# First steps of a gated cross-attention and expert kernel: loads on own semaphores, constants waited for one by one, clearings and zero fills moved

**Profile.** One profiled execution on the slowest core, in us unless ns is written; L12 is line 12 of the kernel. 1 busy time (PEld: TensorE's weight loads), 2 busy tenths in 40 slices (PEclk: granted clock), 3 DMA queues, 4 the chain that ended last, 5 costly groups with the idle time before them and its releaser, 6 DMA issues. The chain is left out here.

```text
span 593.5 us, 12772 instructions
## 1 busy us (share of the span) xinstructions
PE 483.4 (81%) x3787; PEld 360.7 (61%) x3787; DVE 334.0 (56%) x1455; ACT 307.1 (52%) x764; POOL 217.3 (37%) x210
## 2 busy tenths in 40 slices
PE   0359999999999999984549999999924779888884
PEld 0346778788787877863425777777722456666652
DVE  6223578877787877678423222222213577777872
ACT  1346676656566656531203333333403678888872
POOL 5200114444434444546520000000048888888400
PEclk9998777867677767787558999999975898999997
DMA  5971112222222211140120433443142456666521
GB/s 137 189 165 56 55 56 68 79 72 69 71 67 71 73 54 49 46 120 30 33 70 24 107 107 106 106 106 107 36 119 36 101 98 143 141 142 141 128 88 38
DMA packets 85067, 51.98 MB, mean 88 GB/s; under 512 B 7555, under 2 KB 78886, under 8 KB 85030
## 3 DMA queue, kind: packets, MB, share of 16 engines
q1 hardware_dynamic: 73766, 43.09, 27.0%
q0 software_dynamic: 11264, 8.43, 8.2%
HBM read 26.07 MB, written 16.91 MB: 72 GB/s over the span
## 5 line engine op out<-in xcount | busy, mean ns | idle before, releaser
L666 POOL DMA_INDIRECT s_xs<-slots_y,s_gidx x64 | 98.9, 1545 | 154.4 <-DMA slots_y<-s_ye 135.2
L795 ACT ACTIVATE s_ht<-heads,s_cols 128x512 f32<-128x512 f32 x64 | 44.0, 687 | 85.5 <-PE heads L1036 85.2
L147 ACT ACTIVATE s_xn<-s_xs,s_ln_shift,s_ln_rstd 128x128 f32 (+1 forms) x192 | 77.6, 481 | 16.7 <-DVE s_ln_shift L140 16.6
L99 DVE BATCH_NORM_STATS2 s_ln_stats<-s_xs 128x6 f32 (+1 forms) x256 | 54.7, 279 | 35.3 <-DMA s_xs<-slots_y,s_gidx 20.9
L644 POOL DMA_INDIRECT slots_x<-s_xn,s_sidx x64 | 62.9, 983 | 22.9 <-issue 22.9
L1036 PE MATMUL heads<-s_xet,s_w_sb 128*128 128x512 f32 x128 | 60.6, 618 | 1.7 <-DVE s_xet L1396 1.7
L630 POOL TENSOR_TENSOR s_hs<-s_hs,s_head_w 128x512 f32<-128x512 f32 x16 | 20.3, 1269 | 111.5 <-DVE s_hs L1280 111.5
L1043 PE MATMUL bank<-s_w_sb,s_ht 128*128 128x128 f32 x512 | 59.9, 275 | 0.9 <-DVE s_ye L1405 0.9
L1043 PEld LDWEIGHTS bank<-s_w_sb,s_ht 128*128 128x128 f32 x512 | 58.5, 192 | 1.5 <-issue 1.5
L935 PE MATMUL heads<-s_dec_r,s_dec_l 128*128 128x512 f32 x64 | 52.5, 970 | 0.0
L960 PE MATMUL heads<-s_vaug,s_cw 64*64 64x33 f32 x1024 | 49.3, 267 | 0.1
(11 more groups left out here) (190 smaller groups left out, 946.9 us busy)
## 6 DMA issues: line engine op xcount, KB each, us to landing
slots_x<-s_xe SPq DMA_DIRECT2D x8, 516.0 KB, 11.3
s_xe<-slots_x SPq DMA_DIRECT2D x16, 258.0 KB, 3.1
s_xs<-in_x_dram SPq DMA_DIRECT2D x16, 256.0 KB, 2.9
s_ctxb<-in_ctx_dram SPq DMA_DIRECT2D x16, 256.0 KB, 3.2
s_kpt<-s_kt SPq DMA_DIRECT2D x16, 256.0 KB, 2.4
s_w_sb<-in_L_ffn_w_dram SPq DMA_DIRECT2D x16, 256.0 KB, 3.2
slots_y<-s_ye SPq DMA_DIRECT2D x16, 256.0 KB, 2.3
s_ctxv<-in_ctx_dram SPq DMA_DIRECT2D x16, 256.0 KB, 3.5
```

What stands on the lines that cost most here:

```text
L99: last = dve.bn_stats(self.stats[:, i * GT + t, :], tile(t))
L147: last = act.activation(out(t), tile(t), ACT.Identity, bias=self.shift[:, j:j + 1], scale=self.rstd[:, j:j + 1])
L666: pool.indirect_dma_start(out=xs[:, n * D:(n + 1) * D], out_offset=None, in_=slots_y, in_offset=bass.IndirectOffsetOnAxis(ap=gidx[:, n:n + ...
L795: act.activation(ht[:, s_par, c, :], heads[:, c, :], ACT.Gelu_apprx_tanh, bias=col).then_inc(h_done, 1)
```

**Timings so far.**

| | before |
|---|---|
| time, median of 3 | 593.76 us |
| the profiled execution, and its span | 595.22 us, 593.5 us |
| PE / DVE / ACT / POOL busy | 81% / 56% / 52% / 37% |
| first statistics of a group on DVE | 19.36 us |
| first transpose on PE | 24.00 us |
| first product of decay exponents (L935) | 44.8 us |
| granted TensorE clock, 30-45 / 45-60 / 60-75 us | 1.00 / 0.86 / 0.79 |

**Task.**

```python
x = x + tanh(g_xattn[0]) * mlstm(layernorm(x), ctx, ctx, ...)    # 4 heads of 32, decay gates, running max per row
x = x + tanh(g_ffn[0]) * moe(layernorm(x), wg, w1, b1, w2, b2)   # top 1 of 8 experts, capacity 1024
x = x + tanh(g_xattn[1]) * attn(layernorm(x), ctx, ctx, mask)    # softmax(qp kp^T / sqrt(128) + mask) v
x = x + tanh(g_ffn[1]) * (einsum(layernorm(x), CB) * SCB / 127 + bias)
# mlstm of one head:
log_f = log_sigmoid(fg);  cs = cumsum(log_f)
log_d = where(tri, cs - cs.T + ig.T, neg);  m = max(log_d);  d = exp(log_d - m)
c = q @ k.T / sqrt(dh) * d;  n = max(sum(c), exp(-m));  h = c / (n + eps) @ v
```

**Change tried.** The loads of the first steps get semaphores of their own (`g_in` for the two gate scalars, `gates_in` for the gate weights and biases) and x and ctx of group 1 are issued ahead of the remaining parameters. Pool builds `ident` and `tri` first, and each consumer waits for the count of constants that it needs. DVE clears only `zeros` and `dec_l` ahead of step 0; `dec_r` and `qbd` are cleared at the end of step 0, the head weights are made in step 2. The eight fills of `slots_x` are issued two at a time at the end of SyncE's steps 2 to 5.

```diff
--- before.py
+++ after.py
@@ -314,6 +314,8 @@
         bank += [None] * 4 + [ctx.enter_context(nc.psum_tensor(f"bank{i}", [P, 512], F32)) for i in (6, 7)]
 
 
+        g_in = sem("g_in")
+        gates_in = sem("gates_in")
         par_in = sem("par_in")
         late_in = sem("late_in")
         cleared = sem("cleared")
@@ -429,16 +431,20 @@
         def one_row(v):
             return v.rearrange("(a n) -> a n", a=1)
 
-        CONSTS = 30
+        IDENT_AT, ROWS_AT, TRI_AT, CONSTS = 2, 5, 7, 30
         block = ctx.enter_context(nc.Block())
 
-        setup_loads = [
+        g_loads = [
+            (gx[:, :], one_row(g_xattn).to_broadcast([P, 2])),
+            (gf[:, :], one_row(g_ffn).to_broadcast([P, 2])),
+        ]
+        gates_loads = [
             (kqkv[:, :, 0:NH], igate_kernel.rearrange("(k d) h -> d k h", k=3)),
             (kqkv[:, :, NH:], fgate_kernel.rearrange("(k d) h -> d k h", k=3)),
             (gate_bias[:, 0:NH], one_row(igate_bias).to_broadcast([P, NH])),
             (gate_bias[:, NH:], one_row(fgate_bias).to_broadcast([P, NH])),
-            (gx[:, :], one_row(g_xattn).to_broadcast([P, 2])),
-            (gf[:, :], one_row(g_ffn).to_broadcast([P, 2])),
+        ]
+        setup_loads = [
             (rmsb[:, :], one_row(rms_scale).to_broadcast([P, HD])),
             (pw1_sb[:, :], pw1), (pw2_sb[:, :], pw2), (cb_sb[:, :], CB),
             (rows[0:E * FC, :], b1.rearrange("e (c f) -> (e c) f", f=P)),
@@ -477,19 +483,25 @@
                 sp.dma_start(kpt[:, bass.ds(g * GW, GW)], kt[:, q, :]).then_inc(keys_kept[q], 16)
 
             load_x(0, 0)
+            for dst, src in g_loads:
+                sp.dma_start(dst, src).then_inc(g_in, 16)
+            for dst, src in gates_loads:
+                sp.dma_start(dst, src).then_inc(gates_in, 16)
             load_ctx(0, 0)
-            sp.wait_ge(consts, 1)
+            load_x(1, 1)
+            load_ctx(1, 1)
+            sp.wait_ge(consts, ROWS_AT)
             for dst, src in setup_loads:
                 sp.dma_start(dst, src).then_inc(par_in, 16)
-            load_x(1, 1)
-            load_ctx(1, 1)
             for dst, src in late_loads:
                 sp.dma_start(dst, src).then_inc(late_in, 16)
             sp.wait_ge(cleared, 1)
-            for e in range(E):
+            sp.dma_start(slots_y[N:N + P, :], zeros[:, 0:D]).then_inc(filled, 16)
+
+            def fill(e):
+
                 sp.dma_start(slots_rows[:, e, 0:CAP // P, :],
                              zeros.rearrange("p (t d) -> p t d", d=D + 1)).then_inc(filled, 16)
-            sp.dma_start(slots_y[N:N + P, :], zeros[:, 0:D]).then_inc(filled, 16)
 
             def first_pass(at):
                 ahead, _, here, one, two = at
@@ -501,6 +513,9 @@
                     spread_max(*two)
                 if one:
                     keep_keys(*one)
+                if here and isinstance(here[0], int) and 2 * here[0] < E:
+                    fill(2 * here[0])
+                    fill(2 * here[0] + 1)
 
             over_groups(sp, NG, 5, first_pass)
 
@@ -582,21 +597,24 @@
                 ins.then_inc(consts, 1)
                 pool.wait_ge(consts, done)
 
-            step(pool.memset(rows[:, :], 0.0))
             step(pool.memset(ident[:, :], 0.0))
             step(pool.affine_select(out=ident[:, :], in_=ident[:, :], compare_op=ALU.not_equal, fill=1.0, base=0,
                                     pattern=[[-1, P]], channel_multiplier=1))
+            assert done == IDENT_AT
             step(pool.memset(tri[:, :], 1.0))
             step(pool.affine_select(out=tri[:, :], in_=tri[:, :], compare_op=ALU.is_ge, fill=0.0, base=0,
                                     pattern=[[1, P]], channel_multiplier=-1))
+            step(pool.memset(rows[:, :], 0.0))
+            assert done == ROWS_AT
             step(pool.tensor_copy(tri_b[:, :], tri[:, :]))
             step(pool.memset(tri[0:S, S:P], 0.0))
+            assert done == TRI_AT
             step(pool.memset(cap[:, :], 0.0))
             for b in range(2):
                 half = cap[b * S:(b + 1) * S, :]
                 step(pool.affine_select(out=half, in_=half, compare_op=ALU.is_ge, fill=MASKED, base=0,
                                         pattern=[[1, S]], channel_multiplier=-1))
-            pool.wait_ge(cleared, 4)
+            pool.wait_ge(cleared, 3)
             step(pool.memset(dec_r[0:R, :, :], 1.0))
             for q in range(2):
                 step(pool.affine_select(out=dec_r[0:R, q, :], in_=dec_r[0:R, q, :], compare_op=ALU.is_equal, fill=0.0, base=0,
@@ -673,7 +691,7 @@
 
         @block.scalar
         def _(act):
-            act.wait_ge(par_in, PARAMS)
+            act.wait_ge(g_in, 32)
             act.activation(tx[:, :], gx[:, :], ACT.Tanh).then_inc(act_setup, 1)
             act.activation(tf[:, :], gf[:, :], ACT.Tanh).then_inc(act_setup, 1)
 
@@ -701,6 +719,8 @@
                 ln1.act_apply(act, g, 0, lambda t: xn1[:, t, :], xtile(g))
 
             def queries_by_head(g, half, q):
+                if isinstance(g, int) and g == 0:
+                    act.wait_ge(cleared, 4)
                 for h in range(NH):
                     hp = slice(h * HD, (h + 1) * HD)
                     act.activation(qbd[hp, q, :].rearrange("p (b h i) -> p b h i", b=BG, h=NH)[:, :, h, :],
@@ -782,7 +802,6 @@
                     queries(*zero)
 
             act.preload_act_table_set("natural_log_exp_and_others")
-            act.wait_ge(cleared, 2)
             over_groups(act, NG, 7, first_pass)
 
 
@@ -862,11 +881,11 @@
         @block.tensor
         def _(pe):
 
-            pe.wait_ge(consts, CONSTS)
             def fold_weights():
 
                 pe.wait_ge(qbd_done, NH * NG)
                 pe.wait_ge(xt2_done, NG)
+                pe.wait_ge(dve_setup, 3)
                 pe.transpose(bank[0][:, 0:40], rows[0:40, :], ident[0:40, 0:40]).then_inc(pe_setup, 1)
                 pe.transpose(bank[0][:, 128:256], pw2_sb[:, :], ident[:, :]).then_inc(pe_setup, 1)
                 pe.wait_ge(dve_setup, 8)
@@ -893,6 +912,8 @@
                 last.then_inc(ct_done, 1)
 
             def turn_queries(g, half, q):
+                if isinstance(g, int) and g == 0:
+                    pe.wait_ge(consts, IDENT_AT)
                 pe.wait_ge(ln1.applied[0], g + 1)
                 need(pe, qbd_done, NH * g)
                 for t in range(GT):
@@ -914,6 +935,8 @@
 
             def forget_sums(g, half, q):
 
+                if isinstance(g, int) and g == 0:
+                    pe.wait_ge(consts, TRI_AT)
                 pe.wait_ge(gate_steps, nth(g, 3, 3))
                 pe.matmul(bank[6][:, 64:64 + R], tri[:, :], logf[:, :], start=True, stop=True).then_inc(f_ps, 1)
 
@@ -928,6 +951,8 @@
 
             def decay_exponents(g, half, q):
 
+                if isinstance(g, int) and g == 0:
+                    pe.wait_ge(consts, CONSTS)
                 pe.wait_ge(arow_done, g + 1)
                 hold(pe, m_in[q], half * 32 + 32, consts)
                 need(pe, cw_done, nth(g - 1, 2, 2))
@@ -1158,16 +1183,23 @@
         def _(dve):
 
             dve.memset(zeros, 0.0).then_inc(cleared, 1)
-            dve.memset(qbd, 0.0).then_inc(cleared, 1)
-            dve.memset(dec_r[:, :, :], 0.0).then_inc(cleared, 1)
             dve.memset(dec_l[:, :, :], 0.0).then_inc(cleared, 1)
-            dve.wait_ge(par_in, PARAMS)
-            dve.tensor_tensor(kc[:, :], kqkv[:, 1, :], kqkv[:, 2, :], ALU.add).then_inc(dve_setup, 1)
-            dve.wait_ge(act_setup, 2)
-            dve.tensor_scalar(rmsw[:, :], rmsb[:, :], 1.0, tx[:, 0:1], ALU.add, ALU.mult).then_inc(dve_setup, 1)
-            dve.wait_ge(dve_setup, 2)
-            dve.tensor_copy(head_w[:, :].rearrange("p (h d) -> p h d", h=NH),
-                            rmsw[:, :].unsqueeze(1).to_broadcast([P, NH, HD])).then_inc(dve_setup, 1)
+
+            def clear_and_sum():
+
+                dve.wait_ge(gates_in, 16 * len(gates_loads))
+                dve.tensor_tensor(kc[:, :], kqkv[:, 1, :], kqkv[:, 2, :], ALU.add).then_inc(dve_setup, 1)
+                dve.memset(dec_r[:, :, :], 0.0).then_inc(cleared, 1)
+                dve.memset(qbd, 0.0).then_inc(cleared, 1)
+
+            def head_weights():
+
+                dve.wait_ge(par_in, PARAMS)
+                dve.wait_ge(act_setup, 2)
+                dve.tensor_scalar(rmsw[:, :], rmsb[:, :], 1.0, tx[:, 0:1], ALU.add, ALU.mult).then_inc(dve_setup, 1)
+                dve.wait_ge(dve_setup, 2)
+                dve.tensor_copy(head_w[:, :].rearrange("p (h d) -> p h d", h=NH),
+                                rmsw[:, :].unsqueeze(1).to_broadcast([P, NH, HD])).then_inc(dve_setup, 1)
 
             def fold_weights():
 
@@ -1227,6 +1259,8 @@
                 dve.tensor_tensor(am[:, q, :], gates[:, 0, :], bank[6][:, 64:64 + R], ALU.subtract).then_inc(a_done, 1)
 
             def running_max(g, half, q):
+                if isinstance(g, int) and g == 0:
+                    dve.wait_ge(consts, CONSTS)
```

(5 more changed lines are left out.)

**Estimate beforehand.** The prediction took the kernel as bound by waits at the start, later by TensorE. Of 14 us (earlier start) plus 5.5 us (x wait) about 13 survive: 593.8 - 13 = 580.8 us, range 576.5 to 586.5.

**Outcome.** New time over old: 0.9693, so faster.

The kernel after takes 577.09 us (median of four runs, 571.6 to 577.73) against 593.93 us before (four runs, 592.67 to 596.03). The ratio is 0.9693, with a 95% interval of 0.9627 to 0.9758, which is 18.2 us less. A second comparison with the unchanged kernel after gave 577.42 us (576.82 to 577.69) against 594.49 us, ratio 0.9708 (0.9689 to 0.9726), which is 17.4 us less. The profiled execution of the kernel after took 577.31 us, with a span of 575.5 us against 593.5 us. Two runs of one later kernel (582.21 and 583.43 us, the one with the clearings in front) lie more than 1.5% above its fastest, count as slow and are left out where times are compared.

A forecast was written before the change was run, and what follows sets the result against it.

The forecast's parts named there:

- The earlier start: First steps: group 0 needs only its x tile, gate scalars and table load; first transpose near 10 us, some 14 us earlier.
- The 5.5 us wait for x goes: Step 2 on DVE: the 5.5 us wait for group 2's x tile goes, as its load now precedes the fills.
- The fills come back as a queue: Group 0's row of maxima follows about 4.6 MB of DMA; near 175 GB/s it lands at about 29 us, not 42.
- 14 + 5.5 us: Opening: 14 us from the earlier start plus 5.5 us from the x wait, of which about 13 us survive.
- The clearings hold the queries by head and the statistics of group 1: DVE after the first shift: clearing qbd (3.47 us) and dec_r there holds both by about 2 us.
- The later fills fit under PE's work: Later steps: fills of 1 MB in a step of about 13 us are hidden under PE's work.
- The way to the other side: Steps 2 to 5 each wait behind two fills, 22 us against 19.5 won: 596 us; chance of slower 0.02.
- 593.8 - 13: Whole kernel: the 13 us saved before PE fills up, from 45 us on, should reach the end, giving 580.8 us.

**Why the prediction was right in its opening and missed the size.**

Forecast were 580.8 us and 13 us less; measured were 577.1 and 577.4 us, which by the two comparisons is 18.2 us (ratio 0.9693) and 17.4 us (0.9708) less. Taken off the 593.8 us on which the forecast was built, 18.2 us give 575.6 us and 17.4 us give 576.4 us, both just under the low end of its range of 576.5 to 586.5 us.

**The main cause of the outcome: the kernel's start had two bounds, one behind the other, and the change lifted both.** The chain of group 0 waited for all constants and parameters (first transpose at 24.00 us), and then step 2 waited for the x tile of group 2, which stood behind eight zero fills in the DMA queue (5.5 us of DVE). With the whole change in place except that the fills stood in one block again, the first transpose stayed at 9.26 us, DVE then waited 19.83 us for that tile, and the time was that of the kernel before (ratio 1.0002). With the fills spread alone, the time fell by 7.3 us (0.9877), of which the opening gave 3.9 us. With both, the first decay product came at 30.90 instead of 44.8 us, 13.9 us earlier. Which of the waits lifted at the very start (for the last parameter, 3.0 us of DVE before, and for the last constant, 4.3 us) gave how much was not run apart.

**The earlier start, said to be 14 us at the first transpose: right.** It was 14.7 us (24.00 to 9.30), and Pool's constants ended at 20.3 us where about 20 was forecast.

**The 5.5 us wait for x goes: right.** The statistics of group 2 start at 20.36 us with no wait ahead of them.

**The fills come back as a queue in front of the row of maxima, landing near 29 us: right in kind, forecast 2 us too early.** The row was issued at 23.81 us, and the decay product waited 2.0 us for it until 30.90 us. The forecast named four fills, three more tiles and the kept keys, "in all about 4.6 MB", at 175 GB/s. Those alone are 3.2 MB; 4.6 MB come out with all the earlier loads counted in, and 29 us only with a start near 3 us, neither of which the sum says. Four more tiles, not three, were issued ahead of the row (at 12.04, 14.72, 21.25 and 23.24 us), 4.9 MB in all, and the DMA moved 177 GB/s in the mean of the first 31 us. Of 14 + 5.5 us, 13 were said to survive, and 13.9 did. The Trainium skill, page "DMA: Bandwidth & Descriptors", section "Queues, rings and completion order", says that on each DMA engine the descriptors of a ring are taken in ring order; the trace fits this, with up to 6.3 us from issue to landing for these 4 KB rows behind the fills, against at most 4.1 us, and 2.3 us in the median, in the whole kernel before.

**The clearings hold the queries by head and the statistics of group 1 by about 2 us: too little at these two places, right for the maxima behind them, and without effect.** From the first transpose to the queries by head took 7.1 us, against 2.8 us in the kernel before and with the clearings put back in front of the first step; the statistics of group 1 started 10.3 us after those of group 0, against 3.8 us with the clearings in front. At the scan 2.4 us of this were left (14.1 against 11.7 us from the first transpose), and the queue of fills hid them: with the clearings in front the first transpose came 4.8 us later but the first decay product at most 0.7 us.

**The later fills fit under PE's work: right.** PE was busy 14.68 of 15 us with a DMA share of 0.74, as it was with 0.18. The way to the other side that the forecast named, a wait for the row of maxima behind two fills in each of four steps, happened once in the trace, for 2.0 us.

**The step that failed is the last one of the sum, "593.8 - 13": what is saved before TensorE fills up "should reach the end", as if the work behind it kept its length.** It did not. From the scan of group 1 to the end the kernel before took 543.0 us and the kernel after 538.9 us, 4.1 us less, and PE's busy time in it fell by 5.1 us (464.85 to 459.72) for the same matmuls. TensorE's clock goes up and down in this kernel even while PE is busy: before, it fell from 1.00 to 0.50 near 56 us, after 10 us in which PE had been busy for 9.68, and in the 6 us that followed PE was busy throughout. In eight traces of seven kernels, whose work past the opening is the same but for the head weights and, where they are spread, the last fills, the rest ran from 534.7 to 543.2 us. In seven of them it was PE's busy time (457.8 to 464.9 us) plus 78.2 to 79.6 us, so there the spread lies in how fast the same matmuls ran; the eighth, the kernel with the clearings in front, was 534.7 us with PE busy for 459.0 us, so some 3 us of its shortness are less idle time and not the clock. With the start of the new kernel held back by one small load the rest was 537.4 us, with three 540.6 us, on one chip. The Trainium skill, page "TensorE: Matmul & The Clock Gate", section "What's actually happening", says that the monitor behind the gate samples freely and does not restart with the kernel, so that its effect varies from run to run; the runs agree that times vary (those of the kernel with the clearings in front from 573.18 to 580.75 us), but none of them shows the monitor. The same page of the Trainium skill calls activity the thing that releases the throttle; here the clock fell while PE was busy and stayed low for 6 us of full work, and the measurement decides.

What stays open: how much of the 4.1 us is owed to the change for good. The unchanged kernel after repeated its rest (538.3 us), and in the two comparisons the total fell by 4.3 and 3.5 us more than the 13.9 us of the opening, which looks like a property of the program. The kernel with the clearings in front reached the scan of group 1 at nearly the same time (37.79 us, against 37.24 us in the repeat of the kernel after), but needed 534.7 us for its rest, which looks like chance of position. A third reading was not tested by itself, that an early start makes the rest shorter: the four executions that reached this scan by 37.8 us had 534.7 to 538.9 us, the four that reached it at 43.9 to 53.0 us had 540.4 to 543.2 us. The runs show that this part moves with the clock and with the start; they do not show a rule by which it could have been forecast. A sum built from the opening alone can carry this part only as a spread of some 4 us (half of the 8.5 us between the shortest and the longest rest).

**What to carry to other kernels.**

When an early stage has two waits in a row, ask of each what would end last if the other were gone; here spreading the fills alone gave 7.3 us, the early start of the chain alone nothing, and both together 17.4 us. A bulk transfer that nobody needs for long does harm by its place in the queue, not by its bytes: issue it behind the loads of the next steps, in portions that the full engine can hide. In a kernel whose TensorE clock alternates, give a saving in the opening a spread of some 4 us either way for what the clock does to the unchanged work.

**What the runs showed of the hardware.**

- TensorE's clock changed between 1.00 and 0.50 many times in a pass in which PE was 96 to 99% busy, with means of 0.70 to 0.80 over stretches of 50 us, on one core alone. On one chip a shift of the start by 4.9 us went with 3.2 us more for the same work behind it (537.4 and 540.6 us) in one trace of each.
- Two small operations of DVE that made the head weights took 1.01 and 1.96 us in the kernel before, while Pool was busy on `dec_r`, and 0.24 and 0.23 us in the kernel after, with Pool idle. The Trainium skill, page "SBUF — State Buffer", section "SBUF: two separate sides", says that DVE and GpSimd share one pair of ports under an exclusive lock, which DVE needs for operations in a two-port mode or, against a GpSimd operation that reads SBUF, with two SBUF inputs, and that the loser waits for the whole instruction. The trace fits this, as the second one ended at 15.09 us, just after Pool's copy into `dec_r` (13.12 to 15.01 us); in which mode DVE ran, no run shows. In the kernel after another operation was held, the one that reads the variances of group 1: it took 0.88 us instead of 0.17 and ended at 16.02 us, just after the same copy of Pool (14.11 to 16.00 us).
- SyncE issued the first two fills of 516 KB in 1.14 us and the next two, 3.4 us later, in 2.63 us; eight in a row took it 16.91 to 18.25 us. Behind many bytes the issuing itself is so held back, and with it every later load in SyncE's program.
- The kernel before took 594.49 us on one chip and 591.2 us on another (medians of 13 and 7 runs), so times from different chips are compared only through the runs of the kernel before on the same chip.
